# Two products per chunk announced by drains of TensorE in the attention's first pass

### What does this kernel compute?

```python
h = (x @ W.T).reshape(n, H, D)                     # n 3125, H 8, D 32
h_src, h_dst = h[src], h[dst]
alpha = jnp.einsum('ehd,hd->eh', h_src, a_src) + jnp.einsum('ehd,hd->eh', h_dst, a_dst)
enc = jax.nn.relu(edge_attr @ edge_W.T + edge_b).reshape(-1, H, D)
alpha = alpha + jnp.sum(enc * h_dst, axis=-1)
alpha = jnp.where(alpha >= 0, alpha, 0.2 * alpha)
amax = jax.ops.segment_max(alpha, dst, num_segments=n)
ex = jnp.exp(alpha - amax[dst])
denom = jax.ops.segment_sum(ex, dst, num_segments=n)
attn = ex / jnp.maximum(denom[dst], 1e-10)
out = jax.ops.segment_sum(h_src * attn[..., None], dst, num_segments=n)
return out.reshape(n, H * D) + bias
```

### What was edited?

The increment of `heads_done`, which the third product of a chunk carried, is now carried by a drain of TensorE placed after it; the increment of `enc_done` is carried by another drain placed after the encoding product. The products and all waits stay as they were. There are 1616 more instructions on TensorE.

```diff
                     for s in range(3):
-                        ins = pe.matmul(ps[c % 3][:, 0:TW], hot_n[:, i % 3, k * P:(k + 1) * P],
-                                        big_b[:, bass.ds(at + s * TW, TW)], start=(s == 0), stop=(s == 2))
-                    ins.then_inc(heads_done.s, 1)
+                        pe.matmul(ps[c % 3][:, 0:TW], hot_n[:, i % 3, k * P:(k + 1) * P],
+                                  big_b[:, bass.ds(at + s * TW, TW)], start=(s == 0), stop=(s == 2))
+                    pe.drain().then_inc(heads_done.s, 1)
                     if c >= 2:
                         pe.wait_ge(enc_kept.s, enc_kept.n(c - 1))
                     pe.matmul(ps[3 + c % 2][:, 0:D], ea_t[i % 2][0:96, k * P:(k + 1) * P], wexp[0:96, :],
-                              start=True, stop=True).then_inc(enc_done.s, 1)
+                              start=True, stop=True)
+                    pe.drain().then_inc(enc_done.s, 1)
```

### What does the profiler show before the change?

One profiled execution on the slowest core, in us unless ns is written; L12 is line 12 of the kernel. 1 busy time (PEld: TensorE's weight loads), 2 busy tenths in 40 slices (PEclk: granted clock), 3 DMA queues, 4 the chain that ended last, 5 costly groups with the idle time before them and its releaser, 6 DMA issues. The chain is left out here.

```text
span 10600.9 us, 101980 instructions
## 1 busy us (share of the span) xinstructions
PE 5863.5 (55%) x21277; PEld 3328.7 (31%) x21277; DVE 5886.6 (56%) x17788; ACT 2842.6 (27%) x9329; POOL 5780.3 (55%) x6087
## 2 busy tenths in 40 slices
PE   2211344447864444555557777765555578855554
PEld 1100233334433333333334121233333333333332
DVE  8942533330016666544445999976556579942223
ACT  0000000005862222100003787752222236600000
POOL 5776566661006667566662888834555520046665
PEclk9999855558986777777777999987666679966666
DMA  2000111113553333433332555535666645523333
GB/s 79 6 6 6 32 47 46 44 35 125 177 193 100 95 94 95 110 93 93 93 84 76 172 173 171 173 78 153 183 185 186 186 127 175 157 78 93 93 93 83
DMA packets 782889, 1136.27 MB, mean 107 GB/s; under 512 B 161213, under 2 KB 631923, under 8 KB 775629
## 3 DMA queue, kind: packets, MB, share of 16 engines
q0 software_dynamic: 246400, 552.44, 19.7%
q1 hardware_dynamic: 535885, 577.31, 16.7%
HBM read 872.21 MB, written 257.00 MB: 107 GB/s over the span
## 5 line engine op out<-in xcount | busy, mean ns | idle before, releaser
L1159 POOL DMA_INDIRECT ring<-scaled_table,idx_s x832 | 790.0, 949 | 1159.0 <-DVEq L192 771.8
L1028 POOL DMA_INDIRECT big<-x_table,rec_d_sb x808 | 807.1, 999 | 1070.7 <-DMA x_table<-big 721.6
L1759 POOL DMA_INDIRECT ring<-att_table,rec_d_sb x808 | 774.8, 959 | 759.1 <-DVE acc L1869 319.9
L1438 PE MATMUL bank<-ring,wts 128*128 128x512 f32 x1664 | 944.0, 653 | 377.6 <-DVE acc L1425 157.2
L1360 POOL DMA_INDIRECT ring<-y_table,idx_s x832 | 814.9, 979 | 404.1 <-DVEq L192 181.5
L333 POOL DMA_INDIRECT rec_s<-acc,big x784 | 842.3, 1074 | 350.4 <-issue 254.7
L333 POOL DMA_INDIRECT rec_d<-x_res,big x784 | 753.1, 961 | 502.2 <-DVE big L596 254.2
L1159 POOL DMA_INDIRECT ring<-h_table,rec_d_sb x808 | 766.2, 948 | 443.0 <-issue 230.8
L2112 PE MATMUL bank<-ring,acc 128*128 128x256 f32 x1664 | 712.4, 578 | 487.6 <-issue 310.8
L1120 PE MATMUL bank<-big,acc 128*128 128x256 f32 x1616 | 573.6, 527 | 627.6 <-issue 367.9
L1193 PE MATMUL bank<-ring,acc 128*128 128x256 f32 x1616 | 590.8, 511 | 572.7 <-DVE acc L1181 337.2
(11 more groups left out here) (346 smaller groups left out, 12798.6 us busy)
## 6 DMA issues: line engine op xcount, KB each, us to landing
weights_dram<-acc SPq DMA_DIRECT2D x104, 1024.0 KB, 4.5
ring<-weights_dram SPq DMA_DIRECT2D x832, 128.0 KB
rows_spill<-ring SPq DMA_DIRECT2D x808, 128.0 KB
big<-rows_spill SPq DMA_DIRECT2D x808, 128.0 KB, 2.2
ring<-key_dram SPq DMA_DIRECT2D x49, 1024.0 KB
big<-dl_dram SPq DMA_DIRECT2D x50, 512.0 KB
ring<-y_table,idx_s POOLq DMA_INDIRECT x832
ring<-scaled_table,idx_s POOLq DMA_INDIRECT x832
```

Of the source, the lines that this page charges most:

```text
L1028: g.indirect_dma_start(out=xg[:, c % RG, :], out_offset=None, in_=x_table, in_offset=bass.IndirectOffsetOnAxis(ap=recd3i[:, c, D_IDX:D_IDX ...
L1159: g.indirect_dma_start(out=slot[:, c % ring_len, :], out_offset=None, in_=table, in_offset=bass.IndirectOffsetOnAxis(ap=index(c), axis=0)) ...
L1438: pe.matmul(ps[6 + u % 2], oh1[c // 4 % 2][:, c % 4, :], mid[:, c % 2, 0:512], start=(c % GS == 0), stop=(c % GS == GS - 1)).then_inc(summ ...
L1759: g.indirect_dma_start(out=ag[:, n % R3, :], out_offset=None, in_=att_table, in_offset=bass.IndirectOffsetOnAxis(ap=recd3i[:, n, D_IDX:D_I ...
```

### How fast was the old version?

| | |
|---|---|
| time, median of 3 runs | 10601.07 us (10571.14 to 10615.9) |
| profiled execution, its span | 10600.9 us |
| TensorE matmul busy, over the span | 5863.5 us (55%) |
| VectorE busy | 5886.6 us (56%) |
| ScalarE busy | 2842.6 us (27%) |
| GpSimd busy | 5780.3 us (55%) |
| first pass of the attention | about 7243 us to 8570 us |

### What happened to the run time?

Change in run time: +0.72%.

| | before | with the change |
|---|---|---|
| time, median of 18 runs each | 10600.74 us | 10680.53 us |
| ratio | | 1.0072, 95% interval 1.0054 to 1.0089 |
| profiled execution, its span | 10600.9 us | 10641.5 us |
| first pass, first to last encoding product | 7243.5 to 8570.2, 1326.7 us | 7217.4 to 8610.9, 1393.5 us |
| a chunk in that stage, mean | 1.64 us | 1.72 us |

A forecast was written before the change was run, and what follows sets the result against it. The loop of TensorE, ScalarE and VectorE was taken to set the first pass's pace. Slower chunks add 130 us with weight loads hidden, 300 us without; 160 us was taken, giving 10760 us, range 10590 to 10930 us.

The forecast's parts named there:

- The series: First pass, TensorE: drains put heads and encoding products in series, 1.29 to 1.5 us a chunk against 1.13, 130 to 300 us.
- no wait becomes shorter: First pass: the drains move nothing off other engines and shorten no wait, so no time was put for a gain.
- "remote" waits: First pass, ScalarE: 109 waits on something the trace calls remote, 414 us in all; the loop without them takes 1.13 us a chunk.
- the standstills: First pass: stops of some 4 us between stretches of catching up, said to hide some of the added time.
- The strongest way to the other side: ScalarE's remote waits are late announcements that drains deliver on time; about 300 us gone, kernel 10300 us; faster by over 0.5%: 0.14.

### Why was the prediction half right: the direction held, the size was double?

It forecast 10760 us, 160 us slower, in a range from 10590 to 10930 us; measured was 10680.53 us, 80 us slower (ratio 1.0072, 1.0054 to 1.0089), inside the range.

**The main cause.** In the stage that the change touches, the two drains put TensorE in series with itself: the products for the heads and the encoding product no longer overlap, nor do their weight loads, and a chunk takes 1.55 us where it took 0.88 us when nothing held it. 808 chunks at 1.55 us are 1250 us of a stage of 1394 us. With two of the three products of the heads left out, the kernel with the drains came every 1.11 us and its stage took 1263 us, 131 us less: at least that much of the stage hangs on TensorE's series. Against this, the kernel before lost over 400 us to completions of TensorE that came microseconds late, and at the slower pace these losses vanish. The net is +67 us in the stage.

**The series.** The prediction said that a chunk costs 1.29 us with hidden weight loads and about 1.5 us without. Right in kind, and near the upper figure: 1.55 us; the sum, however, took 160 us, near its lower one. The drain adds 0.26 us between heads and encoding (0.92 for 0.66 us) and 0.41 us between encoding and the next heads (0.63 for 0.22 us).

The Trainium skill, page "PSUM — Partial Sum Buffer", section "Engine vs sequencer instructions", says that a drain waits for the engine to go fully idle. The trace agrees: behind the drain the encoding product starts 0.08 us after the modelled end of the heads' last product, where it used to start 0.21 us ahead of it.

**The step that failed: "no wait becomes shorter".** The sum took the 414 us of ScalarE's "remote" waits (waits for which the trace names no releaser) as a fixed loss that stays, put nothing for them, and added the slower pace to the rest, 1.13 us a chunk. They did not stay: 414 us before, none with the drains. Without them the stage of before is 1327 - 414 = 913 us; with the drains the stage is 1394 us and has none of them. By this ledger, an estimate, since no run took the standstills alone away, the series cost 481 us where the prediction had 160 us out of 130 to 300 us, and 414 us came back where it had nothing. Of the 481 us, 337 us are the pace of 1.55 us against 1.13 us (1250 less 913). The other 144 us were in no term: 139 us of them lie in front of four chunks of each batch of 16, where TensorE has the transposes and spreading of once a batch to do or changes to the next batch. Both terms were missed by over 300 us, with opposite signs; that the time still fell inside the range is luck.

**The strongest way to the other side was half of the truth.** It said that the remote waits are late announcements and that a drain would deliver them on time. Late they are: the semaphore of one encoding product moved at 7705.21 us, over 3 us behind the product's modelled end. But the drain is not what makes them prompt. With both drains kept and the increments back on the products, they were prompt too, and the kernel was as slow (1.006). With no drain at all and one more wait that spaces the chunks at 1.73 us, ScalarE's late starts (its starts after the last thing that they need, summed where over 0.3 us) fell from 538 us to 2 us, and the kernel was 1.47% slower. And with a drain behind the heads only, at 1.13 us a chunk, the delay sat in the drain itself, up to 6.5 us of it. So slower chunks are enough to make completions prompt, and they cost more than the late completions did.

**The clock is not what made it slower, as far as the runs can tell.** With the drains TensorE is granted 1.2 GHz in the whole stage, where before it had 2.4 GHz for 417 of the 1327 us. Those stretches had brought one chunk per 1.96 us, against one per 1.53 us at 1.2 GHz, but 306 of the 538 us of late starts lie in them, so this is no price of the clock. The steps compared above, 0.88 us and 1.55 us, are both at 1.2 GHz; and with a drain behind the encoding only the stage ran at 1.2 GHz throughout in 1331 us, about the time of before. No run has the two drains at 2.4 GHz.

**What stays open** is why completions of TensorE are late when chunks can follow each other quickly. Shown not to be it: the carrier of the increment, the number of increments (one instead of two: 538 us of late starts, as before), the bytes of the stores (184 down to 116 GB/s: 533 us), and the density of products alone (one product of the heads for three, no drains: still 416 us). Quick succession is not the whole of it either. In the kernel before, 86 of the 125 starts that were over 2 us late fall on four of the sixteen chunks of a batch, and with one product and no drains half of the lateness (204 of 416 us) falls on one; no run varied what recurs there. The loads of the coming batches are not seen to set it off: in the kernel before, in the 4 us ahead of the long late starts their packets took 2% of the DMA engines' time, against 6% on average. Whether the gathers have a part (37% of the DMA engines' time in these 4 us, 33% on average), or the recording of the trace, wasn't tried.

### What carries over to other kernels?

Before pricing a change that slows one engine down, ask what the waits of the kernel before depend on: a standstill that comes with quick succession can go away with it, and must not be kept in the sum unasked. A wait that the trace puts down to nothing known, on an engine whose ends are modelled, is worth checking against the time at which the semaphore moved. A drain per chunk on TensorE costs what it un-overlaps, here 0.26 and 0.41 us each time; an increment on the product itself costs nothing of that.

### What did the runs show of the hardware that was not expected?

- When chunks could follow each other at 0.88 to 0.91 us, ScalarE started up to 5.8 us late on TensorE's completions in the kernel before, at either level of the clock, and up to 8.1 us late with one product and no drains. The sum fell with the pace: late starts of 538 us before and 147 us at 1.29 us a chunk; at 1.55 us and above, 2 us with the drains, 1 us with drains that carry no increment, 2 us with the spacing wait.
- The profile shows no such delay in the product's own duration: the encoding product of the late case at 7700.59 us has 0.42 us like that of 7699.72 us before it. The Trainium skill, page "Perfetto Trace Analysis", section "Per-engine timelines", says that the end of a TensorE instruction is estimated and not observed. These traces agree: the product of 7700.59 us has 0.42 us of duration, and its semaphore moved at 7705.21 us.
- A drain is not free of it: in the kernel with a drain behind the heads only, one in eight (100 of 808) took over 1.2 us more than the median of 0.65 us, 255 us in all.
- With two of three products left out and no drains, VectorE's own completions were late too: 82 of its reduces, each behind a drain of VectorE, started over 1 us behind the operation before them, 192 us in all, and none in the kernel before. So the lateness is not TensorE's alone.
